# One vision-transformer block on one core: gate counts and blend weights made in tiles of 128 tokens, key terms moved from POOL to DVE

## The diff under test

The token logits are made in tiles of 128 tokens, whose weights (`expo`, `kvw`) need no move; the tokens that a tile takes over from the group before are kept by a small copy on ACT (`token_carry`). The gate count is a scan on DVE along the row of tokens (`count_scan`), transposed with the logits. The shifted key terms are made on DVE, straight out of PSUM, where the gated values stay. The bias of the residual is added by DVE for three of the four groups (`biased_h`) in place of POOL. Two runs of idle matmuls (`fill_gap`, 7 and 5) are put into PE's order. The order of the work on all engines, and the PSUM bank of nearly every product, are laid out anew; of that the cut below shows little.

```diff
-        bh = x_h32[:, DH * TG:(DH + 1) * TG]
+        bhc = x_l32[:, (DH + 1) * TG:(DH + 1) * TG + 2 * TW[-1]].rearrange("p (a t) -> p a t", a=2)
+        bh, count = bhc[:, 0, LEAD:], bhc[:, 1, LEAD:]
...
+        BIASED_BY_POOL = (0,)
...
-            def move_factors(g):
-                sp.wait_ge(kvw_done, g + 1)
-                sp.wait_ge(denom2_done, g + 1)
-                for t, row, n, at, size in pieces(g):
-                    sp.dma_start(zmv[at:at + size, n, 2:5], factors[row:row + size, g, t, 2:5]).then_inc(factors_moved[g], 16)
...
-            move_factors(0)
-            move_factors(1)
-            move_factors(2)
-            move_factors(3)
+            move_residual(3)
             store(0, 0)
             store(0, 1)
-            move_residual(3)
...
-            def shifted_key_terms(g, i):
-                u, key = ((u_kc, key_c), (u_ks, key_s))[i]
-                if i == 0:
-                    pool.wait_ge(kvg_done, g + 1)
-                    pool.wait_ge(key_cs_done, g + 1)
-                if g == 0:
-                    for c in range(C):
-                        pool.wait_ge(x_flipped[c], 32)
-                else:
-                    pool.wait_ge(m_kv_done, 2 * (g - 1) + i + 1)
-                nc.gpsimd.tensor_tensor(halves(u), kvg[:, :, :].rearrange("p h (i l) -> p h i l", i=IPG),
-                                        key[g % 2][:, :, :, 0:L], ALU.mult).then_inc(u_kv_done, 1)
...
-                nc.gpsimd.tensor_tensor(factors[:, g, :, 0], gc[:, g, :], p_minus_half[0:TT, :], ALU.pow).then_inc(gcr_done, 1)
+                n = NTW[g]
+                nc.gpsimd.tensor_tensor(expo[:, g, 0:n, 0], gc[:, g, 0:n], p_minus_half[:, 0:n], ALU.pow).then_inc(gcr_done, 1)
...
-                    act.wait_ge(logits_in_psum, g)
-                nc.scalar.activation(bh[:, :], BH_AT[g][:, 0:TG], ACT.Gelu, bias=vec[:, 10:11], scale=INV).then_inc(bh_done, 1)
+                    act.wait_ge(token_carried, g)
+                nc.scalar.activation(bh, BH_AT[g][:, 0:TG], ACT.Gelu, bias=vec[:, 10:11], scale=INV).then_inc(bh_done, 1)
...
-                    act.wait_ge(logits_in_psum, g)
+                    act.wait_ge(count_done, g)
...
+                n = NTW[g]
+                nc.scalar.activation(expo[:, g, 0:n, 2], above[:, g, 0, 0:n], ACT.Exp, scale=-1.0)
+                nc.scalar.activation(expo[:, g, 0:n, 1], above[:, g, 1, 0:n], ACT.Exp).then_inc(expo_done, 1)
...
-                nc.scalar.activation(factors[:, g, :, 3], denom[:, g, :], ACT.Square,
+                nc.scalar.activation(wide_stats(g)[:, :, 2], denom[:, g, 0:NTW[g]], ACT.Square,
                                      scale=(D * LN_EPS) ** 0.5).then_inc(denom2_done, 1)
...
             def scale_pos(g):
                 act.wait_ge(posT_in_psum, g + 1)
-                act.wait_ge(factors_moved[g], 16 * len(pieces(g)))
+                act.wait_ge(expo_done, g + 1)
...
                     ins = nc.scalar.activation(z_T[g % 2][0:rows(t), t * D:(t + 1) * D], wide(POS_AT[g])[0:rows(t), t, :],
-                                               ACT.Copy, scale=zmv[0:rows(t), NW * g + t, 2:3])
+                                               ACT.Copy, scale=expo[0:rows(t), g, t, 2:3])
                 ins.then_inc(pos_scaled, 1)
...
+            def token_carry(g):
+                act.wait_ge(logits_in_psum, g)
+                nc.scalar.activation(bhc[:, :, 0:LEAD], bhc[:, :, TG:TG + LEAD], ACT.Copy).then_inc(token_carried, 1)
...
+            def biased_h(g):
+                dve.wait_ge(x1T_done, g + 1)
+                dve.wait_ge(bias_done, 1)
+                chained(nc.vector.tensor_tensor(tiles(HT_AT[g]), tiles(HT_AT[g]),
+                                                bias_T[:, :].unsqueeze(1).broadcast_to([TT, NT, D]), ALU.add))
...
             def logits(g):
                 dve.wait_ge(logits_in_psum, g + 1)
                 dve.wait_ge(vec_copied, 1)
-                d, shift = LOGIT_AT[g][0:TT, 0:NT], small[0:TT, 3:4]
-                nc.vector.tensor_scalar(above[:, g, 0, :], d, shift, 0.0, ALU.add, ALU.max)
-                nc.vector.tensor_scalar(above[:, g, 1, :], d, shift, 0.0, ALU.add, ALU.min).then_inc(logit_done, 1)
-                nc.vector.tensor_copy(gate_T[:, g, :], LOGIT_AT[g][0:TT, 16:16 + NT]).then_inc(gate_T_done, 1)
+                n = NTW[g]
+                d, shift = LOGIT_AT[g][:, 0:n], small[:, 3:4]
+                nc.vector.tensor_scalar(above[:, g, 0, 0:n], d, shift, 0.0, ALU.add, ALU.max)
+                nc.vector.tensor_scalar(above[:, g, 1, 0:n], d, shift, 0.0, ALU.add, ALU.min).then_inc(logit_done, 1)
+                nc.vector.tensor_scalar(gc[:, g, 0:n], LOGIT_AT[g][:, 16:16 + n], 1.0, WSCALE * WSCALE, ALU.max,
+                                        ALU.mult).then_inc(gc_done, 1)
 
             def denominators(g):
                 dve.wait_ge(expo_done, g + 1)
-                nc.vector.tensor_reduce(denom[:, g, :], factors[:, g, :, 1:3], mybir.AxisListType.X, ALU.add).then_inc(denom_done, 1)
+                nc.vector.tensor_reduce(denom[:, g, 0:NTW[g]], expo[:, g, 0:NTW[g], 1:3], mybir.AxisListType.X, ALU.add).then_inc(denom_done, 1)
...
             def gated_values(g):
                 dve.wait_ge(kv_in_psum, g + 1)
                 dve.wait_ge(gate_done, g + 1)
-                if g == 0:
-                    dve.wait_ge(ph_cs_done, 1)
-                else:
-                    dve.wait_ge(u_kv_done, 2 * g)
                 for m in range(DH):
-                    ins = nc.vector.scalar_tensor_tensor(out=kvg[:, m, :], in0=KV_AT[g][:, m, 0:TG],
-                                                         scalar=vec_s[:, 6 + m:7 + m], in1=gate, op0=ALU.add,
+                    kv = KV_AT[g][:, m, 0:TG]
+                    ins = nc.vector.scalar_tensor_tensor(out=kv, in0=kv, scalar=vec_s[:, 6 + m:7 + m], in1=gate, op0=ALU.add,
                                                          op1=ALU.mult)
                 ins.then_inc(kvg_done, 1)
 
-            def gate_count(g):
-                dve.wait_ge(count_in_psum, g + 1)
-                nc.vector.tensor_scalar(gc[:, g, :], LOGIT_AT[g][0:TT, 32:32 + NT], 1.0, WSCALE * WSCALE, ALU.max,
-                                        ALU.mult).then_inc(gc_done, 1)
+            def shifted_key_terms(g, i):
+                u, key = ((u_kc, key_c), (u_ks, key_s))[i]
+                if i == 0:
+                    dve.wait_ge(kvg_done, g + 1)
+                    dve.wait_ge(key_cs_done, g + 1)
+                if g == 0:
+                    for c in range(C):
+                        dve.wait_ge(x_flipped[c], 32)
+                else:
+                    dve.wait_ge(m_kv_done, 2 * (g - 1) + i + 1)
+                nc.vector.tensor_tensor(halves(u), KV_AT[g][:, :, 0:TG].rearrange("p h (i l) -> p h i l", i=IPG),
+                                        key[g % 2][:, :, :, 0:L], ALU.mult).then_inc(u_kv_done, 1)
+
+            def count_scan(g):
+                dve.wait_ge(gate_done, g + 1)
+                if g > 0:
+                    dve.wait_ge(token_carried, g)
+                nc.vector.tensor_tensor_scan(count, inside[:, 0:TG], gate, 0.0, ALU.mult, ALU.add).then_inc(count_done, 1)
 
...
             def blend_weights(g):
                 dve.wait_ge(gcr_done, g + 1)
                 dve.wait_ge(expo_done, g + 1)
-                nc.vector.tensor_reduce(factors[:, g, :, 4], factors[:, g, :, 0:2], mybir.AxisListType.X, ALU.mult).then_inc(kvw_done, 1)
+                nc.vector.tensor_reduce(kvw[:, g, 0:NTW[g]], expo[:, g, 0:NTW[g], 0:2], mybir.AxisListType.X, ALU.mult).then_inc(kvw_done, 1)
 
             def blend(g):
-                dve.wait_ge(factors_moved[g], 16 * len(pieces(g)))
+                dve.wait_ge(kvw_done, g + 1)
                 dve.wait_ge(kvT_in_psum, g + 1)
                 dve.wait_ge(pos_scaled, g + 1)
                 for t in range(NTW[g]):
                     r = z_T[g % 2][0:rows(t), t * D:(t + 1) * D]
                     ins = nc.vector.scalar_tensor_tensor(out=r, in0=wide(KVT_AT[g])[0:rows(t), t, :],
-                                                         scalar=zmv[0:rows(t), NW * g + t, 4:5], in1=r, op0=ALU.mult,
+                                                         scalar=kvw[0:rows(t), g, t:t + 1], in1=r, op0=ALU.mult,
...
+            def fill_gap(at, n):
+                pe.wait_ge(dve_step, 1)
+                for _ in range(n):
+                    mm(at[:, 0:128], ones[:, :], ones[:, :], start=True, stop=True)
...
             def token_logits(g):
-                pe.wait_ge(gate_done, g + 1)
+                pe.wait_ge(count_done, g + 1)
                 pe.wait_ge(bh_done, g + 1)
                 pe.wait_ge(vec_copied, 1)
-                for t in range(NT):
-                    mm(LOGIT_AT[g][0:TT, t:t + 1], bh[:, t * TT:(t + 1) * TT], wdiff[:, :], start=True, stop=True)
-                for t in range(NT):
```

(388 more changed lines are left out.)

222 lines of the change are left out of this document (74 added, 148 removed).

## The program it belongs to

```python
h = patches @ W.T + b
x = layernorm(h)
pos_ret = (pos_cos * cumsum(pos_cos * pos_values) + pos_sin * cumsum(pos_sin * pos_values)) / sqrtD
key_cos, key_sin = cos(tanh(x @ Wk + bk) * pi), sin(tanh(x @ Wk + bk) * pi)
gh = gelu(concat([x, shift1(x)]) @ Wg1 + bg1)
value_gates = sigmoid(gh @ Wg2 + bg2)                        # one number for a token
kv_mem_cos = cumsum(shift1(key_cos) * kv_values * value_gates)   # and the same with sin
gate_cumsum = maximum(cumsum(value_gates), 1.0)              # the gate count
kv_ret = (key_cos * kv_mem_cos + key_sin * kv_mem_sin) / (sqrt(gate_cumsum) * sqrtD)
bw = softmax(gelu(x @ Wb1 + bb1) @ Wb2 + bb2)                # the token logits, two a token
blended = bw[..., 0:1] * pos_ret + bw[..., 1:2] * kv_ret
h = h + x + layernorm(blended) @ Wo + bo
h = h + ternary_ffn(layernorm(h))                            # 256 -> 1024 -> 256
```

## Where the time went without the edit

| | before |
|---|---|
| median of 3 runs | 219.79 us |
| the profiled execution: its time / its span | 219.96 us / 218.2 us |
| busy PE | 194.7 us (89%), 1297 matmuls |
| busy DVE | 160.6 us (74%), 371 instructions |
| busy ACT | 132.6 us (61%), 215 instructions |
| busy POOL | 115.3 us (53%), 81 instructions |
| mean granted TensorE clock | 0.945 |
| chain that ended last | PE 56%, DVE 14%, ACT 9%, issue 7%, SP queue 5%, DMA 4% |

### One profiled run, no edit

One profiled execution on the slowest core, in us unless ns is written; L12 is line 12 of the kernel. 1 busy time (PEld: TensorE's weight loads), 2 busy tenths in 40 slices (PEclk: granted clock), 3 DMA queues, 4 the chain that ended last, 5 costly groups with the idle time before them and its releaser, 6 DMA issues.

```text
span 218.2 us, 3651 instructions
## 1 busy us (share of the span) xinstructions
PE 194.7 (89%) x1297; PEld 133.1 (61%) x1297; DVE 160.6 (74%) x371; ACT 132.6 (61%) x215; POOL 115.3 (53%) x81
## 2 busy tenths in 40 slices
PE   7899996999995698599999399879988999999992
PEld 2666564565574655467676255648875986785671
DVE  4567999978657979459979177899697988816533
ACT  0587999723598563687288359995429353936500
POOL 4030194796768746646696942799497611201010
PEclk9999999799997579699999969997999999999999
DMA  6999999900220010000000000000002022000202
GB/s 213 282 287 270 337 371 221 192 13 5 69 69 7 0 60 17 0 0 2 5 0 0 1 5 0 1 0 3 0 2 77 0 66 83 0 0 3 72 0 78
DMA packets 19553, 15.33 MB, mean 70 GB/s; under 512 B 12284, under 2 KB 18352, under 8 KB 19536
## 3 DMA queue, kind: packets, MB, share of 16 engines
q1 hardware_dynamic: 19240, 15.05, 25.7%
q10 hardware_dynamic: 296, 0.06, 0.2%
HBM read 9.47 MB, written 1.61 MB: 51 GB/s over the span
## 4 chain that ended last, share of the span: by engine, by line
PE 56%; DVE 14%; ACT 9%; issue 7%; SPq 5%; DMA 4%; ACTq 2%; POOL 1%; DVEq 0%
PE pair L1573 16%; PE pair L1706 8%; PE pair L1502 8%; PE pair L1683 6%; SPq L451 5%; PE pair L1696 4%; DMA arena<-in_x_dram 3%; DVE arena L1197 3%; PE pair L1526 2%; PE pair L1667 2%; ACT up_f L820 2%; PE pair L1615 2%; DVE st L1082 2%; PE pair L1532 2%; DVE arena L1272 2%
## 5 line engine op out<-in xcount | busy, mean ns | idle before, releaser
L1197 DVE TENSOR_TENSOR_SCAN arena<-inside,arena 128x784 f32<-128x784 f32 x16 | 36.4, 2291 | 0.6 <-POOL arena L550 0.6
L1573 PE MATMUL pair<-x_h,aw_h 128*128 128x392 f16 x88 | 30.5, 347 | 3.7 <-ACT x_h L755 3.7
L1573 PE MATMUL pair<-x_l,aw_h 128*128 128x392 f16 x88 | 30.3, 344 | 0.0
L1573 PE MATMUL pair<-x_h,aw_l 128*128 128x392 f16 x88 | 30.3, 344 | 0.0
L1502 PE MATMUL pair<-x_h,tokw_hl 128*128 128x392 f16 x96 | 26.1, 343 | 1.8 <-DVE aw_f L1126 1.8
L1706 PE MATMUL pair<-dnT,arena 128*128 128x256 f16 (+1 forms) x208 | 25.7, 278 | 0.0
L1683 PE MATMUL pair<-x_h,upT 128*128 128x384 f16 (+1 forms) x64 | 21.2, 332 | 3.0 <-ACT up_f L820 1.5
L1706 PEld LDWEIGHTS pair<-dnT,arena 128*128 128x128 f16 (+1 forms) x208 | 20.2, 100 | 4.3 <-issue 1.5
L557 POOL TENSOR_TENSOR arena<-arena,table 128x784 f32<-128x784 f32 x8 | 17.9, 2243 | 8.4 <-DVE arena L1197 8.4
L1683 PE MATMUL pair<-x_l,upT 128*128 128x384 f16 (+1 forms) x64 | 21.2, 332 | 0.0
L593 POOL TENSOR_TENSOR sr<-ss,p_half 128x3 f32<-128x3 f32 (+1 forms) x4 | 5.0, 1250 | 27.9 <-DVE ss L1283 27.9
(11 more groups left out here) (209 smaller groups left out, 469.0 us busy)
## 6 DMA issues: line engine op xcount, KB each, us to landing
arena<-in_x_dram SPq DMA_DIRECT2D x6, 784.0 KB, 7.7
up_f<-in_L_ffn_w_up_dram SPq DMA_DIRECT2D x1, 1024.0 KB, 9.8
dn_f<-in_L_ffn_w_down_dram SPq DMA_DIRECT2D x1, 1024.0 KB, 12.0
out_dram<-aw_f SPq DMA_DIRECT2D x4, 256.0 KB, 2.1
tokw_f<-in_L_tok_W_dram SPq DMA_DIRECT2D x1, 768.0 KB, 4.5
aw_f<-in_L_attn_Wg_dram SPq DMA_DIRECT2D x1, 512.0 KB, 8.2
out_dram<-aw_f SPq DMA_DIRECT2D x4, 128.0 KB, 2.0
aw_f<-in_L_attn_Wpv_dram SPq DMA_DIRECT2D x1, 256.0 KB, 7.5
```

Source lines behind the costliest of these rows:

```text
L1197: nc.vector.tensor_tensor_scan(m, inside[:, :], u, 0.0, ALU.mult, ALU.add).then_inc(done, 1)
L1573: ins = mm(images(o), w[:, at:at + 128], v, start=(n == 0), stop=(n == total - 1))
```

## On the chip

Change in run time: -7.4%.

The change makes the kernel faster: 204.0 us median (202.94 to 204.67, 4 runs) beside 220.47 us (219.55 to 226.71, 4 runs), a ratio of 0.926 with an interval of 0.919 to 0.933. The gain is 16.5 us where 7.5 were forecast. Ratios are of the runs within 1.5% of the fastest of their kernel; medians and ranges are of all runs. PE is TensorE, DVE VectorE, ACT ScalarE and POOL GpSimd.

A forecast was written before the change was run, and what follows sets the result against it. PE was taken to bound the kernel, so only its waits and lower clock could be gained: 219.8 - 6 (gaps) - 3 (clock) + 1.5 (new DVE waits) is about 212.3 us, range 205.5 to 219.5.

The forecast's parts named there:

- 6 us of PE's gaps gone: In the two worst stretches of the middle, 6 of PE's 8.1 us of gaps were taken as gone.
- 3 us given back by the clock: In the first worst stretch, granted clock 0.74, a higher clock gives back about 3 us of 15.8 us of work.
- 1.5 us of new waits: The work added to DVE was to give 1.5 us of new waits.
- That PE bounds the kernel: Whole kernel: PE busy 194.7 of 218.2 us; the change brings only what PE loses to waits and lower clock.
- the path of the blend weights: SP queue's moves of the factors and ACT's wait before the scaling: claimed part of PE's gaps; moves 5% of wait chain.
- the two stretches that were counted: The two worst stretches of the middle, where PE stands still for 4.2 and 3.9 us.
- one step of the chain, 3.94 us: ACT stands 3.94 us before scaling the positional values, and only then goes on with the GELU PE needs.
- The 16 us added to DVE: Key terms 7.7 us, four half-length scans 4.6, three bias additions 3.6: DVE from 160.6 to about 176 us.
- The case for a slower kernel: Half of DVE's 16 us on the path in the scans' chain, no gaps closed: 227 us; slower by over 1%: 0.12.
- The step over POOL ahead of the scans: A POOL step of 1.72 us ahead of the scans, which the change removes.

## Looking back

### Why the prediction was wrong

The main cause of the gain is that ACT no longer waits for the DMA of the blend weights. ACT works in a fixed order. Ahead of the scaling of the positional values it stood until seven small DMAs of the group, issued one after the other at 0.55 to 0.85 us each, had landed; the GELU that PE needed stood behind that. Taken away in the old order (with the wait of DVE's blend for the same DMAs, and a constant in place of the weights), this wait gave 12.5 us by the medians (220.63 to 208.08); put back alone into the new kernel it cost 9.4 us (204.0 to 213.37), and with the same DMAs made but not waited for the kernel took 203.83 us on another chip. The Trainium skill, on its page "PSUM — Partial Sum Buffer" (section "Engine vs sequencer instructions"), calls the queues of ScalarE, VectorE and GpSimdE strict FIFO. The trace agrees: the GELU for which PE stood for 3.0 and 3.7 us began only as the scaling ended (89.03 and 124.88 us), 2.4 and 3.1 us after PE's last matmul ahead of the wait had ended.

The forecast was 212.3 us: 6 us of PE's gaps gone, 3 us given back by the clock, 1.5 us of new waits. The step that failed is the clock's term: 3 us were taken, 8.7 us were measured.

- The 3 us given back by the clock: PE's busy time fell by 8.7 us (194.7 to 186.0) with seven matmuls more, as the mean clock rose from 0.945 to 0.994. The forecast took the clock of one stretch, 60 to 80 us, where 15.83 us of work at 0.74 would be some 4.1 us shorter at full clock (an estimate from these two numbers), and left the others at nothing. In truth each of the longest gaps was followed by a stretch of low clock: 0.56, 0.50 and 0.71 between 68 and 80 us, 0.76 between 90 and 95 us, 0.91 from 120 to 140 us. A gap cost its own length and the slow matmuls behind it, and closing it paid both.
- That PE bounds the kernel, and that the path of the blend weights makes part of its gaps: right, and borne out by the three runs just named. But of the two stretches that were counted only the one from 120 to 140 us lay on that path. In the other, 60 to 80 us, the first of the DMAs was not yet issued (81.4 us); its 4.2 us of gaps were waits for ACT's copies of the ternary weights (2.6 us) and for the tile `x_l` that DVE makes (1.6 us) behind a stretched scan. Both waits were still there in the old order without the wait for the DMAs.
- The 6 us of PE's gaps taken as gone: about right as a sum, and in part by luck. PE's idle time fell by 7.0 us (23.5 to 16.5), though the gap of 3.0 us at 87 to 90 us, which lay on the path, was in a third stretch and was not counted.
- The waits of ACT were read from one step of the chain, 3.94 us. The list of ACT's waits had 12.4 us in front of the scaling, in four waits.
- The 16 us added to DVE were right for the added instructions (15.6 us), but DVE's busy time rose by 3.7 us only, above all since the scans became 8.2 us shorter. The 1.5 us of new waits did not come on balance: 1.2 us of PE's waits are put down to the new key terms, but its waits for DVE fell in sum from 7.2 to 4.9 us.
- The case for a slower kernel took 4.25 us as the time of a pair of scans. It was one scan, stretched to more than twice the 1.78 us of most others. Its 227 us would be 227.8 by its own terms, 219.8 and half of 16.
- The step over POOL ahead of the scans was counted as a gain to come. The key terms moved to DVE alone gave none: 224.01 us beside 220.63.

How the rest of the gain comes about was read, and not isolated by a run. With the wait put back the new kernel was still 7.3 us faster than the old one (213.37 beside 220.63 us), so the rest of the change brings something while the wait is there. Without the wait the old order took 208.08 us by the median but 203.21 us in the fastest of four runs, as little as the change, so whether 4 us or nothing is left then is open. By the traces, what is left then, if anything, would lie where the old order bunched the 32 transposes of the ternary weights between 65 and 72 us, with waits of 2.3 and 0.3 us for ACT's copies; the 20 us around it ran at a clock of 0.79 without the wait, in a run of 211.54 us, and at 1.00 after the change, which spreads the transposes among the projections from 49 to 69 us. What the scan of the counts in place of the matmul, the reading of the key terms out of PSUM, or the bias sums on DVE bring in the new order was not tried by itself either.

### What to carry to other kernels

A small DMA on the way to an engine with a fixed order can cost more than itself: all that stands behind the waiting instruction stands too. Add up the waits in front of one instruction over all its repetitions, rather than one link of the chain. And price a gap of PE as its length plus the matmuls behind it at the lower clock.

### What the runs showed of the hardware

A scan on DVE can be stretched by POOL. Before the change six of the sixteen scans took clearly longer than 1.8 us. DVE and then POOL of the kernel before, from 66 to 78 us (start, length, what):

```profile
67.39 4.25 DVE L1197 TENSOR_TENSOR_SCAN arena<-inside,arena 128x784 f32<-128x784 f32 x1 [0.58 <-POOL arena L550]
...
73.57 3.83 DVE L1197 TENSOR_TENSOR_SCAN arena<-inside,arena 128x784 f32<-128x784 f32 x1
```

```profile
67.32 1.01 POOL L581 TENSOR_TENSOR factors<-gc,p_minus_half 98x4 f32<-98x4 f32 x1
68.30 1.70 POOL L550 TENSOR_TENSOR arena<-kvg,key_s 128x784 f32<-128x784 f32 x1
...
73.39 2.36 POOL L537 TENSOR_TENSOR res<-res,bias_T 98x1024 f32<-98x1024 f32 x1
```

The first scan ends at 71.64 us, 1.64 us after POOL's second product; the second at 77.40 us, 1.65 us after POOL's bias sum. Most scans take 1.78 us, so by these times each did nearly all of its work after POOL was done. After the change all sixteen take 1.76 to 1.79 us, and it is POOL that waits: a product of 1.7 us takes 3.18 us beside a scan (DVE, then POOL, after the change).

```profile
72.55 1.78 DVE L1183 TENSOR_TENSOR_SCAN arena<-inside,arena 128x784 f32<-128x784 f32 x1
```

```profile
72.66 3.18 POOL L527 TENSOR_TENSOR arena<-arena,table 128x784 f32<-128x784 f32 x1 [3.36 <-DVE arena L1183]
```

The Trainium skill, on its page "SBUF — State Buffer" (section "SBUF: two separate sides"), states that a DVE instruction with two inputs in SBUF and a POOL instruction that reads SBUF share a port pair, which the one that starts first holds for its whole instruction. The trace agrees where POOL's bias sum began 0.18 us ahead of the second scan, and where the scan after the change began 0.11 us ahead of the product. With the first scan above, POOL's second product began 0.91 us behind the scan and still took its usual 1.70 us, so that there POOL went first twice.

That also fits the price of the key terms on DVE: 0.96 us each with one operand in PSUM, but 1.19 and 1.83 us on the mean with both in SBUF, where one was seen at 0.98 us and another at 3.03 us, begun 0.17 us after a POOL instruction of 2.36 us had started.

```profile
69.24 0.98 DVE L1194 TENSOR_TENSOR arena<-kvg,key_c 128x784 f32<-128x784 f32 x1
...
73.96 3.03 DVE L1194 TENSOR_TENSOR arena<-kvg,key_s 128x784 f32<-128x784 f32 x1
```

```profile
73.79 2.36 POOL L537 TENSOR_TENSOR res<-res,bias_T 98x1024 f32<-98x1024 f32 x1
```
